# Layer-3 matmul parts at an even spacing that runs on into the next tile, with the second tile in front of the loop

## The chip, the cores and the metric

The kernel runs on 1 core of one Trainium2 chip. The metric is the device time of the kernel in microseconds (us), lower is better. All times below are in us unless marked ns.

## What is computed

The kernel gathers 40 embedding rows of 16 values for each of 1024 samples (x0, here `e`), runs three layers of a compressed interaction network, and then a dense network of three layers:

```python
x = x0
for k in (k0, k1, k2):                                  # each 128 x (40 or 128) x 40
    x = jnp.einsum('bhd,bmd,ohm->bod', x, x0, k)
    outputs.append(jnp.sum(x, axis=-1))                 # z1, z2, z3: 128 values a sample
h = jnp.concatenate([z1, z2, z3, dense_ctx], axis=1)
h = jnp.maximum(h @ W_top1 + b_top1, 0.0)
h = jnp.maximum(h @ W_top2 + b_top2, 0.0)
y = h @ W_top3
```

Only the sum over d of the third layer is needed. So z3 is made from G[h, m, b] = sum over d of x2[b, h, d] e[b, m, d], as z3 = sum over m of k2[:, m, :]^T G[:, m, b]. That is 40 matmuls, one for each m, and these are "the parts of the third layer".

## The kernel before, in words

The 1024 samples are 8 **tiles** of 128, a tile is 4 **groups** of 32, and a group is 4 **chunks** of 8. Each engine has a program of its own, and they meet at semaphores. Each walks the same raster: a tile is 160 **steps**, 40 in a group and 10 in a chunk (`in_steps`, L225). At a step the engine first does the side work whose table names this step, and then the step's bank work. The tables (`BLOCK_AT`, `PRODUCT_AT`, `Z3_AT` and so on, L57 to L88) are written by hand, and they are the order of each engine's queue: a wait holds everything behind it.

- **Bank work** is the second layer. At each step TensorE makes one bank of Y with three matmuls of 512 columns (L856, L857, L858), in a ring of 5 PSUM banks. Banks of even steps go to ScalarE, which scales them by columns of e in 4 instructions (L658), and GpSimd adds them up (L404, L408). Banks of odd steps go to VectorE, which folds them into `acc` in 4 instructions (L500). A bank is made again 5 steps later, so TensorE waits at step 6 for VectorE's fold of step 1, and at 26 for that of step 21 (L849).
- **TensorE's side work**: the first layer of the next group (`add_block`, L740, and L735 to L737 for three of its seven blocks), the transposes of `prep`, the product G at step 6 of each chunk (`make_G`, L752), and `z3_part(T - 1, m, pP)` (L764), one part of the third layer for the tile before. The parts are summed over m in the PSUM bank `pP`; the last one signals `z3_ps`.
- **VectorE's side work**: the sum of x2 at step 0 of each chunk (L484), products for the first layer (L457) at steps 1, 11, 21 and 31 of a group, `product_rest` (L464) at 9, 19 and 29, and x and z1 near the group's end.
- **ScalarE's side work**: copies of G (L614) at step 8 of a chunk, of eT (L589) at 22, of z2 (L620) at 20, the rounding of products (L609), and `copy_z3` (L626), which moves the finished sum from `pP` to `z3` and signals `z3_ready`. `z3_part` with m = 0 waits for that signal of the tile before.
- GpSimd also issues the gathers (L376), and SP all other DMAs.

In tile T the parts belong to tile T - 1. They stand at steps 24 + 33 m // 10: 24, 27, 30, 33, 37 in group 0, then 12 in group 1, 13 in group 2 and 10 in group 3, the last at 152. ScalarE copies the sum out at step 158. Tile 0 has none. In the last tile they stand one after another at steps 22 to 61, with the copy at 64, since from there on the bank `pP` belongs to the dense network. Its outputs for the earlier samples are `dense_output(n)`: four at steps 0, 5, 10 and 15, which need z3 of the tiles 0 to 5, and the others at 66 + 4n. ScalarE activates each two steps later. G has two halves, chosen by T % 2.

`all_tiles` (L235) writes out tile 0, then a hardware loop over tiles 1 to 6, then tile 7.

Of the kernel before, what the change touches and what calls it, by code (L numbers as in the profile page):

```python
# [7 lines left out]
B, M, D, H = 1024, 40, 16, 128  # L8
# [4 lines left out]
TILES = B // TILE_B  # L13
GROUPS = TILE_B // GROUP_B
# [12 lines left out]
GSTEPS = STEPS * CHUNKS  # L27
# [22 lines left out]
BESIDE = OUTPUTS * (len(PIECES) - 1)  # L50
# [26 lines left out]

SUM_X2, MAKE_G, COPY_G = 0, 6, 8

Z3_AT = [24 + 33 * m // 10 for m in range(M)]  # L80
Z3_AT_LAST = [22 + m for m in range(M)]
Z3_COPY, Z3_COPY_LAST = 158, 64
COPY_Z2 = 20
DENSE_FIRST = 4

LATE, IDLE = 2, 6
DENSE_AT = ([5 * n for n in range(DENSE_FIRST)]
            + [66 + 4 * n for n in range(BESIDE - LATE - DENSE_FIRST)])  # L88


def build(nc, ids, offs, table, ident_in, mask_in, k0a_in, k0b_in, k1_in, k2_in, w1_in, wide_hbm,
# [4 lines left out]
    with ctx:  # L96
# [63 lines left out]
        pP, pX1, pG = bank("pP"), bank("pX1"), bank("pG")  # L160
# [73 lines left out]

        def all_tiles(eng, tile):  # L235
            tile(0)
            with nc.Fori(1, TILES - 1, engines=bass.OrderedEngineSet([eng.engine]),
                         hint_back_edge=True) as t:
                tile(t)
            tile(TILES - 1)  # L240

        def is_tile(T, n):
            return isinstance(T, int) and T == n

        def is_late(T, g):
            return is_tile(T, 0) and g == 0
# [324 lines left out]
        def _(act):  # L571
# [46 lines left out]
            def copy_z2(T):  # L618
                act.wait_ge(g_copied, TILE_CHUNKS * (T + 1))
                act.activation(z2[:, bass.ds(T * TILE_B, TILE_B)],  # L620
                               G[:, bass.ds(T % 2, 1), M, :].rearrange("h one b -> h (one b)"),
                               ACT.Copy).then_inc(z2_ready, 1)

            def copy_z3(T, bank):
                act.wait_ge(z3_ps, T + 1)
                act.activation(z3[:, bass.ds(T * TILE_B, TILE_B)], bank[:, 0:TILE_B],  # L626
                               ACT.Copy).then_inc(z3_ready, 1)
# [17 lines left out]
            def group(T, g, nxt, zero, last):  # L645
                def bank_work(s):
                    c, i = divmod(s, STEPS)
                    if i % 2:
                        return
                    K = T * TILE_CHUNKS + g * CHUNKS + c  # L650
                    a = i // 2
                    done = ADDS * (K - 1) + max(a, 1)
                    if due(done):
                        act.wait_ge(add_done, done)
                    act.wait_ge(y_act, ABANKS * K + a + 1)
                    for q in range(BANK_M):
                        m = a * BANK_M + q
                        o = act.activation(scaled[:, a, q * H:(q + 1) * H],  # L658
                                           Y[s % RING][:, q * H:(q + 1) * H], ACT.Copy,
                                           scale=eT[:, g % 2, c, m:m + 1])  # L660
                    o.then_inc(act_done, 1)

                others = []
                for c in range(CHUNKS):
                    t = g * CHUNKS + c - 2
                    K = T * TILE_CHUNKS + t
                    if due(K + 1):
                        others.append((c * STEPS + COPY_G, lambda K=K, t=t: copy_G(
                            K, T if t >= 0 else T - 1, t % TILE_CHUNKS)))
                if not zero:  # L670
                    copy = Z3_COPY_LAST if last else Z3_COPY
                    if g == COPY_Z2 // GSTEPS:
                        others.append((COPY_Z2 % GSTEPS, lambda: copy_z2(T - 1)))
                    if g == copy // GSTEPS:
                        others.append((copy % GSTEPS, lambda: copy_z3(T - 1, pP)))
                if nxt:
                    others.append((PREP_COPY, lambda: copy_eT(T, g + 1)))
                    others.append((X_HIGH_LATE if is_late(T, g) else X_HIGH,
                                   lambda: x_high(T, g + 1)))
                    if not is_early(T, g + 1):  # L680
                        for k in range(len(SPLIT)):
                            others.append((ROUND_AT[k], lambda k=k: round_product(T, g + 1, k)))
                if last:
                    for n, at in enumerate(DENSE_AT):
                        if min((at + 2) // GSTEPS, GROUPS - 1) == g:
                            others.append((at + 2 - g * GSTEPS, lambda n=n: activate(n)))
                in_steps(bank_work, others)
# [19 lines left out]
        def _(pe):  # L707
# [48 lines left out]
            def z3_part(T, m, bank):  # L756
                if m == 0:
                    pe.wait_ge(g_copied, TILE_CHUNKS * (T + 1))
                    pe.wait_ge(tail_in, 96)
                    if due(T):  # L760
                        pe.wait_ge(z3_ready, T)
                    if is_tile(T, TILES - 2):
                        pe.wait_ge(mlp_act, DENSE_FIRST)
                a = pe.matmul(bank[:, 0:TILE_B], k2[:, m, :],  # L764
                              G[:, bass.ds(T % 2, 1), m, :].rearrange("h one b -> h (one b)"),
                              start=m == 0, stop=m == M - 1)
                if m == M - 1:
                    a.then_inc(z3_ps, 1)
# [91 lines left out]
            def group(T, g, nxt, zero, last):  # L860
                S = T * GROUPS + g

                def bank_work(s):
                    c, i = divmod(s, STEPS)
                    K = T * TILE_CHUNKS + g * CHUNKS + c
                    start = zero and g == 0
                    if i % 2 == 0:
                        if s == 0:
                            pe.wait_ge(xL_ready, S + 1)
                        if start and c == 0:  # L870
                            pass
                        elif start and c == 1 and i < RING:
                            wait_act_bank(K - 1, i // 2)
                        elif i < RING:
                            wait_dve_bank(K - 2, (i + RING) // 2)
                        else:
                            wait_dve_bank(K - 1, (i - RING) // 2)
                        bank(s, g % 2, c, i // 2).then_inc(y_act, 1)
                    elif not (start and c == 0):
                        if i < RING:  # L880
                            wait_act_bank(K - 1, (i + RING) // 2)
                        else:
                            wait_act_bank(K, (i - RING) // 2)
                        half, prior = (g % 2, c - 1) if c else ((g + 1) % 2, CHUNKS - 1)
                        bank(s, half, prior, ABANKS + i // 2).then_inc(y_dve, 1)

                others = []
                for c in range(CHUNKS):
                    t = g * CHUNKS + c - 2
                    K = T * TILE_CHUNKS + t  # L890
                    if due(K + 1):
                        prepared = S + 2 if nxt and c == PREP // STEPS else None
                        others.append((c * STEPS + MAKE_G, lambda K=K, t=t, p=prepared: make_G(
                            K, T if t >= 0 else T - 1, t % TILE_CHUNKS, p)))
                if not zero:
                    for m, at in enumerate(Z3_AT_LAST if last else Z3_AT):
                        if at // GSTEPS == g:
                            others.append((at % GSTEPS, lambda m=m: z3_part(T - 1, m, pP)))
                if nxt:
                    others.append((PREP, lambda: prep(T, g + 1)))  # L900
                    for j, at in enumerate(BLOCK_LATE if is_late(T, g) else BLOCK_AT):
                        others.append((at, lambda j=j: add_block(T, g + 1, j)))
                if last:
                    for n, at in enumerate(DENSE_AT):
                        if at // GSTEPS == g:
                            others.append((at % GSTEPS, lambda n=n: dense_output(n)))
                in_steps(bank_work, others)

            def tile(T):
                last = is_tile(T, TILES - 1)  # L910
                for g in range(GROUPS):
                    group(T, g, not (last and g == GROUPS - 1), is_tile(T, 0), last)
# [97 lines left out]
```

## Time and profile before

| | |
|---|---|
| median of 3 runs | 1317.11 us (1315.74 to 1317.6) |
| the profiled execution | 1317.84 us, its span 1316.0 us |
| TensorE matmul busy | 1271.8 us, 97% |
| VectorE busy | 1154.7 us, 88% |
| ScalarE busy | 858.9 us, 65% |
| GpSimd busy | 1019.3 us, 77% |
| granted TensorE clock | full (0.999 of 2.4 GHz) over the span |

How to read it: an engine's busy time is the union of its instructions. Matmuls are pipelined, so those of one line overlap with the next. The rows further down come from three views: windows (busy time of each engine in a stretch), waits (who waited for whom in a stretch), and the timeline (instructions of one engine in order of time, with the idle time in front of one in square brackets and who ended it). A window that starts at the second matmul (L857) of step 0 of a group and ends at that of the next group is the length of the group.

### The profile page before, as it was taken

The numbers are of one execution on the slowest core, as the hardware profiler recorded it, in microseconds if no ns is written. First come the engines' busy times: TensorE is split into PE (matmuls) and PEld (weight loads), VectorE is DVE, ScalarE is ACT, GpSimd is POOL, SyncE is SP. The second block draws the span as 40 slices with busy tenths as digits, with TensorE's granted clock in tenths as the row PEclk, the third lists the DMA queues.
The fourth block names the chain that finished last, engine by engine and source line by source line (L and its number), as shares of the span: only waits on it lengthen the run. The fifth ranks groups of instructions, "written<-read, shape, count | busy, mean of one in ns | idle before, by whom it ended". The sixth has DMA issues, their size and how long they took to land.

```text
span 1316.0 us, 26691 instructions
## 1 busy us (share of the span) xinstructions
PE 1271.8 (97%) x5632; PEld 989.4 (75%) x5632; DVE 1154.7 (88%) x3072; ACT 858.9 (65%) x2890; POOL 1019.3 (77%) x867
## 2 busy tenths in 40 slices
PE   1899999999999999999999999999999999999999
PEld 1577777777777777777777777777777777887777
DVE  3698899999999999999999999999999998877664
ACT  2566776666766667666766667666676666666562
POOL 7898888888888878888888878888788887653441
PEclk9999999999999999999999999999999999999999
DMA  6353222222222222222222222222222222220000
GB/s 188 87 188 94 54 67 71 71 59 63 63 49 59 68 71 64 61 59 50 58 68 71 63 60 59 49 59 68 71 64 61 58 52 56 69 55 16 4 4 2
DMA packets 136340, 84.03 MB, mean 64 GB/s; under 512 B 94175, under 2 KB 104671, under 8 KB 135968
## 3 DMA queue, kind: packets, MB, share of 16 engines
q1 hardware_dynamic: 125984, 80.28, 22.3%
q0 software_dynamic: 10240, 2.64, 2.7%
q14 instruction: 97, 0.79, 0.2%
q8 instruction: 19, 0.31, 0.1%
HBM read 76.31 MB, written 3.94 MB: 61 GB/s over the span
## 4 chain that ended last, share of the span: by engine, by line
PE 82%; DVE 10%; issue 5%; POOL 3%; DVEq 1%; DMA 1%; ACT 0%; SPq 0%; POOLq 0%
PE Y L856 19%; PE Y L858 19%; PE Y L857 19%; PE pX L740 8%; DVE acc L500 6%; PE pP L764 5%; PE pG L752 5%; DVE prod L457 2%; POOL rows L376 2%; PE pX L735 1%; PE pX L736 1%; PE pX L737 1%; DVE prodL L464 1%; PE pP L806 1%; PE pG L764 1%
## 5 line engine op out<-in xcount | busy, mean ns | idle before, releaser
L658 ACT ACTIVATE scaled<-Y,eT 128x128 f32<-128x128 f32 x2560 | 732.2, 371 | 406.3 <-PE Y L858 395.5
L500 DVE SCALAR_TENSOR_TENSOR acc<-Y,eT,acc 128x128 f32<-128x128 f32 x2560 | 700.8, 339 | 113.4 <-PE Y L858 97.8
L856 PE MATMUL Y<-k1H,xH 128*128 128x512 f32 x1280 | 596.0, 466 | 10.9 <-DVE acc L500 8.4
L408 POOL TENSOR_TENSOR acc<-acc,scaled 128x512 f32<-128x512 f32 x384 | 500.3, 1303 | 122.7 <-ACT scaled L658 113.4
L858 PE MATMUL Y<-k1H,xL 128*128 128x512 f32 x1280 | 502.9, 393 | 0.0
L857 PE MATMUL Y<-k1L,xH 128*128 128x512 f32 x1280 | 501.9, 392 | 0.0
L376 POOL DMA_INDIRECT rows<-in_table,idx x300 | 320.9, 1070 | 49.9 <-issue 25.0
L856 PEld LDWEIGHTS Y<-k1H,xH 128*128 128x128 f32 x1280 | 241.5, 189 | 93.6 <-DVE acc L500 27.8
L857 PEld LDWEIGHTS Y<-k1L,xH 128*128 128x128 f32 x1280 | 242.4, 189 | 70.7 <-issue 31.8
L858 PEld LDWEIGHTS Y<-k1H,xL 128*128 128x128 f32 x1280 | 240.4, 188 | 55.2
L404 POOL TENSOR_TENSOR acc<-scaled 128x512 f32<-128x512 f32 x128 | 167.8, 1311 | 91.3 <-ACT scaled L658 90.1
L457 DVE TENSOR_TENSOR prod<-prod,eRep 120x512 f32<-120x512 f32 x224 | 177.5, 824 | 7.3 <-DMA prod<-e 7.2
L740 PE MATMUL pX<-prod,w 120*128 120x512 f32 x280 | 143.8, 597 | 3.3 <-DVE prod L457 3.3
L484 DVE TENSOR_REDUCE x<-acc 128x128 f32<-128x512 f32 x128 | 138.1, 1079 | 5.5
L764 PEld LDWEIGHTS pP<-G,k 128*128 128x128 f32 x560 | 105.4, 188 | 29.0
L464 DVE TENSOR_TENSOR prodL<-prod,prodH 120x512 fp32r<-120x512 f32 x84 | 122.1, 1453 | 0.0
L764 PE MATMUL pP<-G,k 128*128 (+1 forms) x560 | 107.1, 272 | 0.0
L752 PE MATMUL pG<-eBlk,x 128*128 128x328 f32 x256 | 91.5, 438 | 1.1 <-issue 0.5
L740 PEld LDWEIGHTS pX<-prod,w 120*128 120x128 f32 x280 | 52.1, 190 | 18.5 <-DVE prod L457 6.9
L614 ACT ACTIVATE G<-pG 128x328 f32 (+1 forms) x128 | 59.2, 462 | 5.6 <-PE pG L752 5.6
L752 PEld LDWEIGHTS pG<-eBlk,x 128*128 128x128 f32 x256 | 47.8, 188 | 12.1 <-DVE x L484 1.1
L609 ACT ACTIVATE prodH<-prod 120x512 fp32r<-120x512 f32 x84 | 54.2, 646 | 0.0
(81 smaller groups left out, 455.5 us busy)
## 6 DMA issues: line engine op xcount, KB each, us to landing
prod<-e SPq DMA_DIRECT2D x224, 240.0 KB
eRep<-e SPq DMA_DIRECT2D x32, 240.0 KB
rows<-in_table,idx POOLq DMA_INDIRECT x300
eBlk<-eT SPq DMA_DIRECT2D x256, 10.0 KB
e<-rows SPq DMA_DIRECT2D x192, 20.0 KB
G<-in_k SPq DMA_DIRECT2D x1, 2560.0 KB, 11.5
mixed<-e SPq DMA_DIRECT2D x64, 40.0 KB
k<-in_k SPq DMA_DIRECT2D x1, 2560.0 KB
```

The lines of the kernel that those rows point to most:

```text
L376: pool.indirect_dma_start(rows[:, half, q, :], None, table, bass.IndirectOffsetOnAxis(which, 0)).then_inc(gathered[half], 16)
L404: pool.tensor_tensor(total, scaled[:, 0, :], scaled[:, 1, :], ALU.add).then_inc(add_done, 1)
L408: pool.tensor_tensor(total, total, scaled[:, i, :], ALU.add).then_inc(add_done, 1)
L457: dve.tensor_tensor(prod[:, j, :], prod[:, j, :], eRep[:, g % 2, :], ALU.mult).then_inc(prod_ready, 1)
L500: dve.scalar_tensor_tensor(total, Y[s % RING][:, q * H:(q + 1) * H], eT[:, g % 2, c, m:m + 1], total, ALU.mult, ALU.add).then_inc(stt_done, 1)
L658: o = act.activation(scaled[:, a, q * H:(q + 1) * H], Y[s % RING][:, q * H:(q + 1) * H], ACT.Copy, scale=eT[:, g % 2, c, m:m + 1])
L740: pe.matmul(pX1[:, :], w0[:, j, :], prod[:, j, :], start=j == 0, stop=j == BLOCKS - 1).then_inc(prod_used, 1)
L752: pe.matmul(pG[:, 0:GCOLS], x2[:, t % 2, :], eBlk[:, c, :, :].rearrange("n b m -> n (b m)"), start=True, stop=True).then_inc(g_ps, 1)
L764: a = pe.matmul(bank[:, 0:TILE_B], k2[:, m, :], G[:, bass.ds(T % 2, 1), m, :].rearrange("h one b -> h (one b)"), start=m == 0, stop=m == M ...
L856: pe.matmul(y_, xH[:, half, x], k1H[:, w], start=True, stop=False)
L857: pe.matmul(y_, xH[:, half, x], k1L[:, w], start=False, stop=False)
L858: return pe.matmul(y_, xL[:, half, x], k1H[:, w], start=False, stop=True)
```

## The change

The parts now stand at steps 24 + 4m, counted from the start of the tile that follows theirs: 34 of them below 160, and the last 6 in the next tile, at its steps 0, 4, ..., 20. The copy of the sum moves to step 22 of that next tile. `z3_steps(T)` and `z3_copies(T)` list what a tile runs. Tile 1 has no left-over parts, so it is written out in front of the loop, which now runs over tiles 2 to 6. The last tile runs the 6 left-over parts of tile 5 at steps 0 to 5 and copies at 7, then the 40 of tile 6 at 24 to 63, with the copy at 66. The first four dense outputs move from steps 0, 5, 10, 15 to 8, 12, 16, 20, and the others from 66 + 4n to 68 + 4n.

```diff
-Z3_AT = [24 + 33 * m // 10 for m in range(M)]
-Z3_AT_LAST = [22 + m for m in range(M)]
-Z3_COPY, Z3_COPY_LAST = 158, 64
+Z3_AT = [24 + 4 * m for m in range(M)]
+Z3_NEXT = sum(at < GROUPS * GSTEPS for at in Z3_AT)
+Z3_AT_LAST = [24 + m for m in range(M)]
+Z3_COPY, Z3_COPY_NEXT, Z3_COPY_LAST = 22, 7, 66
...
-DENSE_AT = ([5 * n for n in range(DENSE_FIRST)]
-            + [66 + 4 * n for n in range(BESIDE - LATE - DENSE_FIRST)])
+DENSE_AT = ([8 + 4 * n for n in range(DENSE_FIRST)]
+            + [68 + 4 * n for n in range(BESIDE - LATE - DENSE_FIRST)])
...
         def all_tiles(eng, tile):
             tile(0)
-            with nc.Fori(1, TILES - 1, engines=bass.OrderedEngineSet([eng.engine]),
+            tile(1)
+            with nc.Fori(2, TILES - 1, engines=bass.OrderedEngineSet([eng.engine]),
                          hint_back_edge=True) as t:
...
+        def z3_steps(T):
+
+            if is_tile(T, 0):
+                return []
+            last = is_tile(T, TILES - 1)
+            rest = [] if is_tile(T, 1) else [
+                (m - Z3_NEXT if last else Z3_AT[m] - GROUPS * GSTEPS, T - 2, m)
+                for m in range(Z3_NEXT, M)]
+            return rest + ([(Z3_AT_LAST[m], T - 1, m) for m in range(M)] if last else
+                           [(Z3_AT[m], T - 1, m) for m in range(Z3_NEXT)])
+
+        def z3_copies(T):
+
+            if is_tile(T, TILES - 1):
+                return [(Z3_COPY_NEXT, T - 2), (Z3_COPY_LAST, T - 1)]
+            return [] if is_tile(T, 0) or is_tile(T, 1) else [(Z3_COPY, T - 2)]
...
-                if not zero:
-                    copy = Z3_COPY_LAST if last else Z3_COPY
-                    if g == COPY_Z2 // GSTEPS:
-                        others.append((COPY_Z2 % GSTEPS, lambda: copy_z2(T - 1)))
-                    if g == copy // GSTEPS:
-                        others.append((copy % GSTEPS, lambda: copy_z3(T - 1, pP)))
+                if not zero and g == COPY_Z2 // GSTEPS:
+                    others.append((COPY_Z2 % GSTEPS, lambda: copy_z2(T - 1)))
+                for at, of in z3_copies(T):
+                    if at // GSTEPS == g:
+                        others.append((at % GSTEPS, lambda of=of: copy_z3(of, pP)))
...
-                if not zero:
-                    for m, at in enumerate(Z3_AT_LAST if last else Z3_AT):
-                        if at // GSTEPS == g:
-                            others.append((at % GSTEPS, lambda m=m: z3_part(T - 1, m, pP)))
+                for at, of, m in z3_steps(T):
+                    if at // GSTEPS == g:
+                        others.append((at % GSTEPS, lambda of=of, m=m: z3_part(of, m, pP)))
```

## Rows read from the trace of the kernel before

**Rows 1.** The page, busy time, share of the span and instructions of each engine.

```profile
PE 1271.8 (97%) x5632; PEld 989.4 (75%) x5632; DVE 1154.7 (88%) x3072; ACT 858.9 (65%) x2890; POOL 1019.3 (77%) x867
```

**Rows 2.** Windows, tile 4: length; PE, PEld, DVE, ACT, POOL busy; clock; DMA share, GB/s.

```profile
648.38:801.84 153.46, 152.33 (x674) 119.01 (x673) 144.79 (x385) 105.94 (x360) 127.42 (x109) 1.00 0.25 62
```

**Rows 3.** Windows: group 0 of tiles 1, 2, 3, then groups 1, 3 of tile 3.

```profile
189.05:227.70 38.65, 37.52 (x162) 28.74 (x160) 37.46 (x97) 26.98 (x92) 32.71 (x28) 1.00 0.25 62
342.48:380.08 37.60, 37.34 (x162) 28.74 (x160) 37.05 (x97) 27.06 (x93) 32.88 (x28) 1.00 0.25 63
494.92:533.60 38.68, 37.53 (x162) 28.74 (x160) 37.50 (x97) 27.07 (x93) 32.69 (x28) 1.00 0.25 61
533.60:571.99 38.39, 38.39 (x173) 30.23 (x172) 35.56 (x97) 26.35 (x90) 31.62 (x28) 1.00 0.25 61
...
610.38:648.38 38.00, 38.00 (x170) 29.79 (x168) 35.71 (x97) 26.13 (x90) 31.41 (x28) 1.00 0.25 62
```

**Rows 4.** Timeline of TensorE, tile 3 group 1: one part between two banks, then none.

```profile
562.27 0.39 PE L857 MATMUL Y<-k1L,xH 128*128 128x512 f32 x1
...
563.18 0.40 PE L857 MATMUL Y<-k1L,xH 128*128 128x512 f32 x1
...
563.88 0.39 PE L857 MATMUL Y<-k1L,xH 128*128 128x512 f32 x1
```

**Rows 5.** Waits (total, times, longest), tile 3: group 0 (two rows), group 1, group 3.

```profile
DVE acc L500 <- PE Y L858: 0.7, 2, 0.5
PE Y L856 <- DVE acc L500: 1.1, 2, 0.9
...
DVE acc L500 <- PE Y L858: 2.4, 4, 0.9
...
DVE acc L500 <- PE Y L858: 1.9, 5, 0.7
```

**Rows 6.** Timeline of TensorE: steps 6, 24, 26 (group 0), 26 (group 1), 6 (group 3).

```profile
500.61 0.50 PE L856 MATMUL Y<-k1H,xH 128*128 128x512 f32 x1 [0.24 <-DVE acc L500]
...
517.10 0.38 PE L764 MATMUL pP<-G,k 128*128 x2
...
520.33 0.50 PE L856 MATMUL Y<-k1H,xH 128*128 128x512 f32 x1 [0.91 <-DVE acc L500]
...
559.02 0.47 PE L856 MATMUL Y<-k1H,xH 128*128 128x512 f32 x1
...
616.10 0.47 PE L856 MATMUL Y<-k1H,xH 128*128 128x512 f32 x1
```

**Rows 7.** Timeline of VectorE: step 21 of groups 0 and 1, step 1 of group 3.

```profile
516.85 2.39 DVE L457 TENSOR_TENSOR prod<-prod,eRep 120x512 f32<-120x512 f32 x2
519.17 1.63 DVE L500 SCALAR_TENSOR_TENSOR acc<-Y,eT,acc 128x128 f32<-128x128 f32 x6
...
555.56 1.28 DVE L457 TENSOR_TENSOR prod<-prod,eRep 120x512 f32<-120x512 f32 x2
556.76 1.38 DVE L500 SCALAR_TENSOR_TENSOR acc<-Y,eT,acc 128x128 f32<-128x128 f32 x5
...
614.47 1.63 DVE L500 SCALAR_TENSOR_TENSOR acc<-Y,eT,acc 128x128 f32<-128x128 f32 x6
```

**Rows 8.** Timeline of GpSimd, at step 21 of tile 3's group 0.

```profile
517.21 1.48 POOL L404 TENSOR_TENSOR acc<-scaled 128x512 f32<-128x512 f32 x1 [0.17 <-ACT scaled L658]
```

**Rows 9.** Timeline of ScalarE, with one row of TensorE (L858), tiles 3, 6 and 7.

```profile
515.54 0.32 ACT L589 ACTIVATE eT<-pG 128x160 f32<-128x160 f32 x1
...
1108.04 0.31 ACT L626 ACTIVATE z<-pP 128x128 f32 x1
...
1110.51 0.39 PE L858 MATMUL Y<-k1H,xL 128*128 128x512 f32 x1
...
1111.00 1.14 ACT L658 ACTIVATE scaled<-Y,eT 128x128 f32<-128x128 f32 x4 [1.62 <-PE Y L858]
...
1138.82 1.40 ACT L658 ACTIVATE scaled<-Y,eT 128x128 f32<-128x128 f32 x5 [2.56 <-issue]
```

## The prediction

> **What bounds the kernel now.** I read the page's busy shares first: TensorE is busy 97% of the span, and a change that moves matmuls can win only what little it waits [rows 1]. So the question is where those waits lie. I cut tile 3 (494.92 to 648.38 us) into its four groups, at the second matmul of step 0 of each. A whole loop tile takes 153.46 us (tile 4, [rows 2]; tile 3 takes the same); the groups of tile 3 take 38.68, 38.39, 38.39 (the third repeats the second's row) and 38.00 [rows 3]. TensorE is busy for all of groups 1 and 3, but for only 37.53 of 38.68 us in group 0.
>
> Count the layer-3 parts in those windows, by the schedule. Group 0's window has 6 (steps 24 to 37, and the one of step 40 in front of the next bank), groups 1 and 2 have 12 each, group 3 has 10. One part between two banks costs TensorE about 0.22 us: the second matmuls of three banks stand 0.91 us apart with a part between and 0.70 without [rows 4]; 0.225 fits the four windows. Without parts a TensorE-bound group is then 38.39 - 12 x 0.225 = 35.69, or 38.00 - 10 x 0.225 = 35.75; I take 35.7. Group 0 should last 35.7 + 6 x 0.225 = 37.05 and lasts 38.68: **1.63 us are stall**. Tile 1's group 0 has the same (38.65), tile 2's only 37.60 - 37.05 = 0.55 [rows 3].
>
> The waits say on whom. In group 0 TensorE waits 1.1 us for VectorE's fold, while VectorE waits for TensorE 0.7 us; in groups 1 and 3 TensorE waits for nothing of VectorE's, and VectorE waits 2.4 and 1.9 us [rows 5]. The places are steps 6 and 26: gaps of 0.24 and 0.91 us in front of the first matmul of the bank [rows 6]. These banks reuse the Y bank that VectorE folds at steps 1 and 21, where a reduction and two products stand ahead of the fold in its queue. At step 21 the products take 2.39 us, the fold starts at 519.17, lasts about 1.0, and TensorE starts 0.16 later, at 520.33 [rows 6, 7]. In group 1 the same two products take 1.28, the fold starts at 556.76 and TensorE needs the bank only at 559.02 [rows 6, 7]: counting to the start of the next matmul there are 2.26 us where 1.16 is the blocked case, so 1.1 to spare. At step 6 of group 3 it is 614.47 to 616.10, so 0.47 to spare [rows 6, 7].
>
> So in steps 0 to 23, which carry no part, TensorE runs ahead of VectorE, uses up its ring and waits; in the rest VectorE has 1.9 to 2.4 us a group to spare.
>
> **The change part by part.** *Spread.* No part is added or taken away: 280 in the main run before and after. Now one stands at every fourth step, 34 in the tile and 6 in steps 0 to 20 of the next: 10 in each group. A TensorE-bound group lasts 35.7 + 10 x 0.225 = 37.95, a tile 151.8 against 153.46. For this, VectorE must keep up. Its own time in a group is the length less its waits: 38.39 - 2.4 = 36.0 in group 1, 38.00 - 1.9 = 36.1 in group 3, 38.68 - 0.7 = 38.0 in group 0, where it lost time to the long products and to its own lateness. With 36.1 it has 1.85 us a group to spare. Locally, group 3 is already the new density: parts at 3, 6, ..., 19, 22 and 26. The new steps 36, 0 and 4 ahead of bank 6 stand against its 39 (of the group before), 3 and 6, so its 0.47 to spare carries over or falls by one part, to 0.25. Between bank 17 and bank 26 the new group has parts at 20 and 24, where group 1 had 20, 23 and 26: 1.1 less one part leaves 0.85. I take no stall in tiles 2 to 6, with 0.3 us a tile as the upper bound.
>
> *By tile.* Tile 1 carries 34 parts instead of 40: -1.35 us. Its group 0 still has nothing before step 24, so it keeps its stall (0); VectorE leaves that group late, and the thinner parts may cost 0.1 at step 6 of group 1. Tile 2: -0.55. Tiles 3 to 6: 4 x -1.63 = -6.5. Tile 7 takes 6 parts more: +1.35.
>
> *The handover in tile 7.* Parts of tile 5 run at its steps 0 to 5, ScalarE copies them out at 7, and the first dense output needs that copy and the bank pP at TensorE's step 8. Before, the copy lay at step 158 of tile 6 and was done when dense began. ScalarE does the copy behind the four products of bank 6. After the third matmul of a bank ScalarE starts 0.49 us later (1110.51 to 1111.00), the four take 1.14 and a copy 0.31 [rows 9]: 1.94 us. TensorE has only the rest of bank 6 (0.23) and bank 7 (0.69): it stands idle for about 1.0, and 0.16 for the signal, so **+1.1**. Queued behind that wait is everything of TensorE, so it is paid in full; VectorE and GpSimd only wait with it. Bounds: 0, if ScalarE's order turns out looser, and 1.3.
>
> *The later dense slots* move by 2 steps (66 + 4n to 68 + 4n). The first still has 2 steps between z3's copy and itself, as before. Each output waits for the activation two steps earlier. Now some slots (8 to 12, 28 to 32, 36 to 40 of a group) have four bare banks between them, 2.75 us, against a product-copy-activate time of 0.49 + 1.14 + 0.5 after a bank whose third matmul starts 0.46 in: 2.6, and about 0.3 more where a copy of G stands in the queue too. 0 to 0.2 at each of 2 or 3 places: I take +0.3, bounds 0 and 0.8.
>
> *The handover in the loop.* The copy is at ScalarE's step 22, and part 0 of the next set at TensorE's 24, where the wait is new. ScalarE works off the queue in time there: the copy of eT, also of step 22, starts at 515.54 [rows 9], so z3's copy would take that place and end by 515.9; TensorE's step 24 was at 517.10, after the 3 banks 21 to 23 and a block. 1.2 us to spare, cost 0. If ScalarE ran later by more, each us would be paid once a tile. The copy of eT behind it is delayed by 0.31, and its reader (the product G of step 26) stands 3 us later. The first write of G into the half that the late parts read is at ScalarE's step 28, behind the copy.
>
> *Tile 1 written out.* Same instructions, with constants in place of registers. Parts in the written-out tile 7 cost what they cost in the loop, so nothing on TensorE. No DMA moves and SP and POOL keep their order. After the loop's end ScalarE and VectorE each show one gap put down to issue, 2.56 us for ScalarE at about step 26 [rows 9], and none at the back edges. Tile 7's dense work covers it. It can fall elsewhere now; beside the wait at step 8 it would cost up to 2.5, beside group 0's dense work nothing. The Trainium skill ("Runtime: NRT & Kernel Launch", Instruction fetch mechanics) says that a taken branch breaks sequential prefetch, which makes straight-line code the safe form; the single gap after the loop fits it, and the back edges without a gap do not ask for any saving here.
>
> **Sum.** -1.35 + 0.1 - 0.55 - 6.5 + 1.35 + 1.1 + 0.3 = -5.55 us. The profiled execution took 1317.84 us for a span of 1316.0; the median of the runs is 1317.11, so 0.7 lower. From the profiled one: 1312.3; from the median: **1311.6**.
>
> **The rivals.** (A) *The stall only shrinks.* VectorE's products collide with GpSimd's additions: in group 0 the two products of 2.39 us stand beside a GpSimd addition that began at 517.21 and took 1.48 [rows 7, 8], and in tile 2 the same two were short and its stall 1.1 us smaller. If one such collision of 1.1 us comes ahead of bank 26 once a tile, the 0.85 to spare leave 0.25 of stall, 1.3 over 5 tiles; ahead of bank 6, the 0.25 to spare leave 0.85, 4.3 over 5 tiles. Time 1312.9 to 1315.9. Against it: groups 1 to 3 hold this alignment in every loop tile, and show none. The Trainium skill ("SBUF — State Buffer", on the shared port pair) gives the rule: a VectorE operation with two SBUF inputs and a GpSimd operation lock each other out for a whole instruction. The stretched products agree. By that rule alone any new timing re-deals the collisions, which is this rival.
>
> (B) *The issue gap hits the handover*: +2.5, so 1314.1, with the rest as forecast.
>
> (C) *Slower: every group becomes VectorE-bound, like group 0.* It decides where VectorE's own time passes 37.95 us a group; at 36.1 that takes two lost collisions of 1.1 us in each group (38.3). All groups would then last 38.68: a tile 154.7, +1.26 in tiles 3 to 6 (5.0), +2.3 in tile 2, +1.3 in tile 1, and +1.35 + 1.4 in tile 7: +11, 1328. For it: group 0 shows that regime. Against it: groups 1 to 3 wait for TensorE at lengths near the new one, group 3 at 38.00.
>
> (D) *Tile 1 recovers its own stall too or the handover costs nothing*: -6.6 to -8, 1309.1 to 1310.5.
>
> **How the numbers follow.** Forecast (1310.3 to 1313.0) 0.62, D 0.10, A 0.13, B 0.05, C or any other slower way 0.10. The range 1309.2 to 1315.2 holds the forecast, nearly all of D, B and most of A. A measurement of this kernel can tell about 0.2%, 2.6 us, from no change: faster means below 1314.5. Faster: 0.62 + 0.10 + 0.04 + half of A, 0.06, = 0.82; same 0.09; slower 0.09.
>
> **What would show it.** Windows of tiles 3 to 6: four groups of 37.9 to 38.0 us and a tile of 151.8, the gaps ahead of banks 6 and 26 gone, VectorE's waits near 1.8 us in each group. Tile 1 near 152.1 with its gaps in group 0 kept. In tile 7 one TensorE wait of about 1 us, for ScalarE's z3 copy at the first dense output. Wrong if the tile stays above 153, if the waits for folds reappear at other steps, or if TensorE waits for ScalarE at step 24 of each tile.

## The result, and the profile after

The changed kernel takes 1308.48 us (median of 6 runs, 1306.93 to 1311.0) beside 1317.36 for the kernel before (6 runs). The ratio is 0.9936, 95% interval 0.9927 to 0.9946, so **8.4 us faster** (7.1 to 9.6). The forecast was 5.55 us faster with a range of 1309.2 to 1315.2: right in its sign and in where most of the gain lies, too small by a third, and the measured median lies below the range.

The profiled execution of the changed kernel took 1311.0 us, its span 1309.1, and started slowly: tile 1's group 0 begins at 190.62 us, against 189.05 in the trace of the kernel before. Over the traces of this study in which GpSimd does its whole work that start lies anywhere between 186.3 and 190.6 us, whichever kernel it is. So I compare from the start of tile 1 on: 1316.0 - 189.05 = 1126.95 us before, 1309.1 - 190.62 = 1118.48 after, 8.47 less, which agrees with the timed runs.

Line numbers are shifted by 20 or 21: L856 to L858 are now L876 to L878, L764 is L784, L500 is L521, L457 is L478, L658 is L679, L626 is L647. The windows, cut as in [rows 2, 3]: group 0 of tiles 1, 2, 3, groups 1 and 3 of tile 3, and the whole of tile 4. Columns: length, busy time of TensorE matmul, TensorE weight load, VectorE, ScalarE, GpSimd, then clock and DMA.

```profile
190.62:228.96 38.34, 37.26 (x159) 28.50 (x158) 37.56 (x97) 26.77 (x92) 33.02 (x28) 1.00 0.25 62
342.64:380.54 37.90, 37.90 (x170) 29.80 (x169) 35.70 (x97) 26.69 (x93) 31.81 (x28) 1.00 0.26 63
494.22:532.11 37.89, 37.89 (x170) 29.78 (x168) 35.90 (x97) 26.62 (x92) 32.04 (x28) 1.00 0.26 63
532.11:570.00 37.89, 37.89 (x169) 29.79 (x168) 35.93 (x97) 26.37 (x90) 32.02 (x28) 1.00 0.26 62
...
607.89:645.79 37.90, 37.90 (x170) 29.79 (x168) 36.04 (x97) 26.38 (x90) 31.95 (x28) 1.00 0.26 62
...
645.79:797.36 151.57, 151.57 (x673) 119.17 (x672) 143.55 (x385) 105.74 (x359) 127.79 (x109) 1.00 0.26 62
```

All groups of a loop tile are now equal, and TensorE is busy for the whole of each. A tile takes 151.57 us instead of 153.46. Tile 1's group 0, whose first 24 steps still have no parts, keeps its stall.

The waits of TensorE over the whole span (total, times, longest):

```profile
PE Y L876 <- DVE acc L521: 3.1, 5, 1.1
...
PE pP L820 <- ACT z L647: 0.5, 1, 0.5
```

The waits for VectorE's folds were 8.4 us in 14 places and are 3.1 in 5, of which only two lie behind tile 0, in tile 1's group 0 (banks 6 and 26). The second row is new: the first dense output of tile 7, waiting for ScalarE's copy of z3, which started at 1109.32 and took 0.34:

```profile
1109.87 0.67 PE L820 MATMUL pP<-z,w 128*128 128x256 f32 x2 [0.48 <-ACT z L647]
```

How close the loop tiles come to that wait: VectorE, then TensorE, tile 3's group 0, around the folds of steps 1 and 21 and the banks 6 and 26. They answer to [rows 6, 7].

```profile
498.31 1.89 DVE L521 SCALAR_TENSOR_TENSOR acc<-Y,eT,acc 128x128 f32<-128x128 f32 x7
...
516.19 1.28 DVE L478 TENSOR_TENSOR prod<-prod,eRep 120x512 f32<-120x512 f32 x2
517.39 1.89 DVE L521 SCALAR_TENSOR_TENSOR acc<-Y,eT,acc 128x128 f32<-128x128 f32 x7
```

```profile
499.53 0.64 PE L876 MATMUL Y<-k1H,xH 128*128 128x512 f32 x1
...
518.98 0.65 PE L876 MATMUL Y<-k1H,xH 128*128 128x512 f32 x1
```

From the start of the fold to the bank there are 1.22 us at bank 6 and 1.59 at bank 26, where 1.16 is the blocked case. So 0.06 and 0.43 us to spare. It holds, but at bank 6 only just.

Where the 8.47 us came from, by the starts of the tiles (L857, now L877, of step 0):

| stretch | before | after | forecast of the difference | measured |
|---|---|---|---|---|
| tile 1 | 153.43 | 152.02 | -1.25 | -1.41 |
| tile 2 | 152.44 | 151.58 | -0.55 | -0.86 |
| tiles 3 to 5 | 460.38 | 454.71 | -4.9 | -5.67 |
| tile 6 to the end | 360.70 | 360.17 | +1.1 | -0.53 |
| sum | 1126.95 | 1118.48 | -5.6 | -8.47 |

Tile 6 by itself fell by 1.9 us (forecast 1.6), and tile 7 grew by about 1.4 (forecast 2.75).

### The profile page after: what moved, and what is told of

Read it like the earlier page. It is cut to its first block, busy times and chain, and to the rows that moved or that the text cites. A ratio compares the mean times of both kernels' runs of the same rounds, so it can differ in the third digit from the quotient of the medians.

```text
span 1309.1 us, 25812 instructions
## 1 busy us (share of the span) xinstructions
PE 1269.3 (97%) x5632; PEld 991.0 (76%) x5632; DVE 1149.7 (88%) x3072; ACT 857.8 (66%) x2890; POOL 1026.0 (78%) x867
## 4 chain that ended last, share of the span: by engine, by line
PE 90%; DVE 4%; POOL 3%; issue 2%; ACT 0%; DMA 0%; SPq 0%; POOLq 0%; ACTq 0%
PE Y L876 21%; PE Y L878 21%; PE Y L877 21%; PE pX L760 8%; PE pG L772 5%; PE pP L784 5%; DVE acc L521 2%; POOL rows L397 2%; PE pX L755 1%; PE pX L756 1%; PE pX L757 1%; DVE prod L478 1%; PE pP L826 1%; PE pG L784 1%; PE pP L820 1%
## 5 line engine op out<-in xcount | busy, mean ns | idle before, releaser
L679 ACT ACTIVATE scaled<-Y,eT 128x128 f32<-128x128 f32 x2560 | 732.0, 371 | 399.4 <-PE Y L878 384.0
L521 DVE SCALAR_TENSOR_TENSOR acc<-Y,eT,acc 128x128 f32<-128x128 f32 x2560 | 698.7, 339 | 111.1 <-PE Y L878 95.5
L876 PE MATMUL Y<-k1H,xH 128*128 128x512 f32 x1280 | 596.2, 466 | 5.6 <-DVE acc L521 3.1
L878 PE MATMUL Y<-k1H,xL 128*128 128x512 f32 x1280 | 502.8, 393 | 0.0
L877 PE MATMUL Y<-k1L,xH 128*128 128x512 f32 x1280 | 502.1, 392 | 0.0
L397 POOL DMA_INDIRECT rows<-in_table,idx x300 | 326.5, 1088 | 50.5 <-issue 26.1
L876 PEld LDWEIGHTS Y<-k1H,xH 128*128 128x128 f32 x1280 | 241.6, 189 | 84.7 <-DVE acc L521 22.8
L877 PEld LDWEIGHTS Y<-k1L,xH 128*128 128x128 f32 x1280 | 242.5, 189 | 72.5 <-issue 31.3
L878 PEld LDWEIGHTS Y<-k1H,xL 128*128 128x128 f32 x1280 | 240.6, 188 | 54.7
L478 DVE TENSOR_TENSOR prod<-prod,eRep 120x512 f32<-120x512 f32 x224 | 170.7, 794 | 7.1 <-DMA prod<-e 7.1
L760 PE MATMUL pX<-prod,w 120*128 120x512 f32 x280 | 144.5, 599 | 3.7 <-DVE prod L478 3.5
L784 PEld LDWEIGHTS pP<-G,k 128*128 128x128 f32 x560 | 105.4, 188 | 27.6
L784 PE MATMUL pP<-G,k 128*128 (+1 forms) x560 | 107.1, 272 | 0.0
L760 PEld LDWEIGHTS pX<-prod,w 120*128 120x128 f32 x280 | 48.8, 192 | 14.8 <-DVE prod L478 7.8
```

The lines of the kernel that those rows point to most:

```text
L397: pool.indirect_dma_start(rows[:, half, q, :], None, table, bass.IndirectOffsetOnAxis(which, 0)).then_inc(gathered[half], 16)
L478: dve.tensor_tensor(prod[:, j, :], prod[:, j, :], eRep[:, g % 2, :], ALU.mult).then_inc(prod_ready, 1)
L521: dve.scalar_tensor_tensor(total, Y[s % RING][:, q * H:(q + 1) * H], eT[:, g % 2, c, m:m + 1], total, ALU.mult, ALU.add).then_inc(stt_done, 1)
L679: o = act.activation(scaled[:, a, q * H:(q + 1) * H], Y[s % RING][:, q * H:(q + 1) * H], ACT.Copy, scale=eT[:, g % 2, c, m:m + 1])
L760: pe.matmul(pX1[:, :], w0[:, j, :], prod[:, j, :], start=j == 0, stop=j == BLOCKS - 1).then_inc(prod_used, 1)
L784: a = pe.matmul(bank[:, 0:TILE_B], k2[:, m, :], G[:, bass.ds(T % 2, 1), m, :].rearrange("h one b -> h (one b)"), start=m == 0, stop=m == M ...
```

## The experiments

**Only tile 1 written out.** Is any of the gain that of straight-line code?

```diff
             tile(0)
-            with nc.Fori(1, TILES - 1, ...
+            tile(1)
+            with nc.Fori(2, TILES - 1, ...
```

> The kernel before with tile 1 written out in front of the loop and nothing else. Theory (the whole gain is TensorE no longer running into VectorE's folds, and written-out code costs and gives nothing): no change, 0 +- 1 us to 1317.4, tile 1's group 0 keeps its 38.65 us, loop tiles stay at 153.46. Rival (straight-line code is what gave the extra 3 us that the forecast missed): -2 to -3 us, seen in tile 1 or at the end of the loop. The gap that ScalarE and VectorE show after the loop may move to another step.

Measured: 1316.45 us, ratio 1.0 (0.9991 to 1.001). Tile 1's group 0 took 38.55, tile 3 took 153.48. So no gain that a timed run can tell. But the trace has one difference of 0.8 us, in group 3 of tile 7: from its step 0 to the last bank, first the kernel before, then this one:

```profile
1251.14:1294.33 43.19, 42.59 (x200) 33.59 (x199) 30.45 (x96) 27.30 (x96) 21.85 (x17) 1.00 0.02 4
```

```profile
1248.88:1291.30 42.42, 42.35 (x200) 33.67 (x199) 30.48 (x96) 27.24 (x96) 21.89 (x17) 1.00 0.01 3
```

The kernel before has a gap ahead of the product G at step 26 there, which the profile puts down to no other engine; with tile 1 written out the same matmul follows at once:

```profile
1277.65 0.79 PE L752 MATMUL pG<-eBlk,x 128*128 128x328 f32 x2 [0.54 <-issue]
```

```profile
1274.46 0.39 PE L859 MATMUL Y<-k1H,xL 128*128 128x512 f32 x1
1274.69 0.71 PE L753 MATMUL pG<-eBlk,x 128*128 128x328 f32 x2
```

The changed kernel does not have it either (42.46 us for this stretch). That is -0.73 to -0.77 us, more than the 0.54 shown as idle, since the matmuls of a stream overlap and this one could not. The gap stands at this place in all four traces whose loop starts at tile 1 (0.43 to 0.54, also where VectorE is faster), and in none of the eight with tile 1 written out. So it hangs on how the code is laid out, not on the order of the work; what in the layout makes it is not shown. The Trainium skill ("Runtime: NRT & Kernel Launch", Instruction fetch mechanics) describes instructions fetched block by block ahead of the sequencer and says that the cost of crossing a block is mostly hidden; a gap with no releaser that moves with the code fits that, but no row here names the fetch.

**One product less ahead of the fold**, in the kernel before.

```diff
-PRODUCT_AT = [None, 1, 1, 11, 11, 21, 21]
+PRODUCT_AT = [None, 1, 3, 11, 13, 21, 23]
```

> The kernel before, parts as they were, but VectorE's second product at each of the steps 1, 11, 21 moved two steps later (3, 13, 23), so that one product instead of two stands ahead of the fold that TensorE's bank 5 steps on waits for. Theory 1 (the stall is the queue ahead of the fold at the moment when TensorE has run ahead in steps 0 to 23): that fold comes 0.65 to 1.2 us earlier, the gaps ahead of banks 6 and 26 of group 0 shrink to 0 to 0.4, a loop tile falls from 153.46 to about 152.2, in all -5 to -8 us, with the stalls of tiles 0 and 1 shrinking too. Theory 2 (VectorE as a whole is the bound of group 0, whatever the order of its work): the wait moves to another bank and the group stays near 38.6; 0 to -1 us.

Measured: 1316.69 us, ratio 1.0004 (0.9995 to 1.0014). Theory 1 missed. Group 0 of tile 3 even took 38.91 us:

```profile
493.90:532.81 38.91, 37.79 (x162) 28.65 (x160) 38.43 (x97) 26.97 (x93) 33.71 (x28) 1.00 0.25 61
```

The gap at bank 6 went, as theory 1 had it, but one of 1.01 stayed at bank 26. VectorE's rows say why: two products and a product_rest, each alone in the queue now, still took 1.7 to 2.1 us.

```profile
503.65 0.76 DVE L464 TENSOR_TENSOR prodL<-prod,prodH 120x512 fp32r<-120x512 f32 x1
...
506.60 0.67 DVE L457 TENSOR_TENSOR prod<-prod,eRep 120x512 f32<-120x512 f32 x1
...
511.99 2.10 DVE L464 TENSOR_TENSOR prodL<-prod,prodH 120x512 fp32r<-120x512 f32 x1
...
516.15 2.08 DVE L457 TENSOR_TENSOR prod<-prod,eRep 120x512 f32<-120x512 f32 x1
...
519.20 1.74 DVE L457 TENSOR_TENSOR prod<-prod,eRep 120x512 f32<-120x512 f32 x1
```

The same instructions take 0.67 and 0.76 us at other times. So the time is lost in VectorE's operations on two SBUF tensors, and putting the products apart only moved the stall to the other bank. What stretches them is for the next run to show.

**GpSimd's additions cut short**, in the kernel before and in the changed one. Both leave out columns 64 to 511 of every addition of GpSimd, and clear the accumulators once ahead of the first tile; all other work stays. Each ran once, so only their traces are read. This is the kernel before:

```diff
-    pool.tensor_tensor(total, scaled[:, 0, :], scaled[:, 1, :], ALU.add)
+    pool.tensor_tensor(total[:, 0:64], scaled[:, 0, 0:64], scaled[:, 1, 0:64], ALU.add)
...
-    pool.tensor_tensor(total, total, scaled[:, i, :], ALU.add)
+    pool.tensor_tensor(total[:, 0:64], total[:, 0:64], scaled[:, i, 0:64], ALU.add)
```

> The kernel before with GpSimd's additions cut from 512 columns to 64; the sums over the first half of the second layer are left incomplete, the order of all work stays. Theory 1 (the stall of group 0 is VectorE time lost where its operations on two SBUF tensors meet GpSimd's additions): VectorE's pairs of products at step 21 take 1.28 instead of 2.39, product_rest 0.7 instead of 1.0 to 2.4, the gaps ahead of banks 6 and 26 of group 0 go, group 0 of tiles 3 to 6 falls from 38.68 to 37.05 to 37.3, a loop tile to about 151.9. Theory 2 (VectorE's own work in steps 0 to 26 is too much for TensorE without parts): gaps stay at 0.5 or more, group 0 at 37.7 or more.

Measured (1301.03 us): groups 0 and 1 of tile 3, its group 3, and group 3 of tile 0, which has no parts at all:

```profile
484.83:521.86 37.03, 37.03 (x162) 28.90 (x161) 33.25 (x97) 26.97 (x93) 15.94 (x28) 1.00 0.26 64
521.86:560.25 38.39, 38.39 (x174) 30.24 (x172) 33.24 (x97) 26.29 (x90) 15.11 (x28) 1.00 0.25 62
598.64:636.63 37.99, 37.99 (x169) 29.79 (x168) 32.70 (x97) 26.04 (x90) 15.51 (x28) 1.00 0.25 62
145.60:181.22 35.62, 35.62 (x150) 27.56 (x149) 32.84 (x97) 26.32 (x90) 15.77 (x28) 1.00 0.27 67
```

Group 0 fell from 38.68 to 37.03 and nothing else in the tile moved: **the stall of 1.65 us is VectorE time lost against GpSimd's additions**. VectorE's busy time fell from 37.50 to 33.25, and the products of step 21 took 1.28:

```profile
505.21 1.28 DVE L460 TENSOR_TENSOR prod<-prod,eRep 120x512 f32<-120x512 f32 x2
```

The Trainium skill ("SBUF — State Buffer", SBUF: two separate sides) has the rule that a VectorE operation with two SBUF inputs and a GpSimd operation that reads SBUF lock each other out for a whole instruction. The 4.25 us of VectorE in this group and the two products agree. This trace also gives what I had to guess: a TensorE-bound group without parts lasts 35.62 us.

The same cut in the changed kernel:

> The changed kernel with the same cut of GpSimd's additions (the same sums left incomplete). Theory: its tiles 2 to 6 wait for nobody, so a faster VectorE gives nothing there: groups of 37.89 us as before the cut, VectorE's waits for TensorE growing from 1.4 to 3 us or more a group; only tiles 0 and 1, whose group 0 has no parts ahead of step 24, gain 1 to 3 us. Rival (small waits that the windows hide still sit in the 37.89): groups of 37.7 or less.

Measured (1300.79 us): group 0 of tile 3 took 37.89, with VectorE busy 33.01 instead of 35.90.

```profile
483.83:521.72 37.89, 37.89 (x169) 29.80 (x168) 33.01 (x97) 26.54 (x92) 15.76 (x28) 1.00 0.25 63
```

As the theory had it: the loop tiles of the changed kernel wait for nobody. Tile 1's group 0 fell from 38.34 to 36.75.

The two runs together size the cause. Their tile 1 begins at 181.22 and 181.83 us and their spans are 1299.2 and 1299.0, so from there on they take 1118.0 and 1117.2: with short additions the change is worth 0.8 us, where it is worth 8.47 with full ones. Some 7.6 of the 8.47 us are thus time that the full additions cost in the kernel before and that the change takes back.

**The parts at even places, but none run on.** The kernel before, the last six of the changed kernel's places put into group 3.

```diff
-Z3_AT = [24 + 33 * m // 10 for m in range(M)]
+Z3_AT = sorted([24 + 4 * m for m in range(M - 6)] + [137 + 4 * m for m in range(6)])
```

> The kernel before with the parts at 24 + 4m as in the change, but the last six, which run on in the change, put between the others of group 3 (17, 21, ..., 37 of it), the copy still at step 158. Theory: groups 1 and 2 are the changed kernel's, 37.89, group 3 with 15 parts lasts 39.0 to 39.1, group 0 still has its head of 24 steps without parts and its stall, 38.4 to 38.6: a tile of 153.2 to 153.6, no gain. Rival (the even spacing of 4 is what helps): a tile near 152. It also says what a part costs at these places: 10 parts took 38.00 in group 3 of the kernel before and 37.89 in the changed one.

Measured (one execution, 1314.66 us), the four groups of tile 3:

```profile
494.65:532.59 37.94, 37.01 (x159) 28.52 (x158) 36.94 (x97) 26.81 (x92) 32.79 (x28) 1.00 0.26 62
532.59:570.48 37.89, 37.89 (x169) 29.79 (x168) 36.01 (x97) 26.37 (x90) 32.00 (x28) 1.00 0.25 62
570.48:608.38 37.90, 37.90 (x170) 29.78 (x169) 35.93 (x97) 26.38 (x90) 31.97 (x28) 1.00 0.25 62
608.38:647.42 39.04, 39.04 (x179) 30.91 (x178) 35.66 (x97) 26.38 (x90) 31.28 (x28) 1.00 0.24 60
```

A tile of 152.77 us, 0.7 below the kernel before and below what I expected. Group 0 holds 5 parts, 35.62 + 5 x 0.227 = 36.76, and lasts 37.94: 1.2 of stall are left, at bank 26. The one at bank 6 is all but gone (the step ahead of it takes 1.30 us, and 1.24 where nothing is waited for). The head of this group is as bare as before, so what helped is most likely the crowded group 3, which keeps TensorE back just before it. Running on is what removes the rest. And a part's cost depends on its place: 10 parts make 37.89 - 35.62 = 2.27 us here and in the changed kernel, 0.227 each, while the 10 of the old group 3 make 2.38 and the 12 of group 1 make 2.77, 0.238 and 0.231 each. By tile: 153.46 - 1.65 = 151.81 before without its stall, 151.57 after, so **0.24 us a tile from the places alone**. Why the places differ isn't settled.

**Six parts later in the head**, in the changed kernel.

```diff
-Z3_AT = [24 + 4 * m for m in range(M)]
+Z3_AT = [24 + 4 * m if m < 34 else 170 + 2 * (m - 34) for m in range(M)]
```

> The changed kernel with the six left-over parts at steps 10, 12, ..., 20 of the next tile instead of 0, 4, ..., 20: each group still carries 10, but none stands ahead of bank 6 of group 0. In the changed kernel the fold that bank 6 waits for ends 0.22 us ahead of TensorE where 0.16 is the blocked case. Theory 1 (what counts is the work that TensorE has directly ahead of banks 6 and 26): two parts fewer ahead of bank 6, 0.44 us, so a gap for VectorE's fold comes back there, group 0 of tiles 2 to 6 grows from 37.89 to 38.2 to 38.4, +1.7 to +2.5 us in all. Theory 2 (it is the number of parts in a group that counts): no change, 37.89.

Measured: 1310.75 us, ratio 0.9953 (0.9939 to 0.9967), so most likely slower than the change's 0.9936, though the intervals touch. The trace is sharper. Tile 3's groups 0 and 3:

```profile
492.49:530.91 38.42, 38.36 (x172) 29.95 (x171) 35.63 (x97) 26.77 (x93) 32.10 (x28) 1.00 0.24 62
...
606.69:644.36 37.67, 37.67 (x168) 29.57 (x166) 35.83 (x97) 26.08 (x89) 31.81 (x28) 1.00 0.24 63
```

One part has moved from group 3's window to group 0's (11 and 9 instead of 10 and 10), 0.22 us, which my expectation had overlooked. The rest of the growth, 38.42 - 37.89 - 0.23 = 0.30, is the wait that came back at bank 6, and a tile lasts 151.87 instead of 151.57. Theory 1 in kind, at a smaller price: 1.5 us over five tiles.

**Half of the parts left out**, in the changed kernel.

```diff
 def z3_part(T, m, bank):
+    if m % 2 and m != M - 1 and not is_tile(T, TILES - 1) and not is_tile(T, TILES - 2):
+        return
```

> The changed kernel, leaving out 19 of the 40 parts (the odd m but the last) for the samples of tiles 0 to 5: the third layer's sum is incomplete there. 5 parts in a group, one more in group 0. Theory 1 (at 10 parts a group VectorE is only just ahead, and its own floor is the 37.4 us of tile 0's group 3, which has no parts): groups of 37.2 to 37.6 us, not 36.8, and gaps for folds at banks 6 or 26 in every group. Theory 2 (VectorE has the 1.85 us a group to spare that the forecast gave it): each part left out saves its 0.22 us, groups of 36.8, a tile of 147.4.

Measured (one execution, 1291.7 us), groups 0, 1 and 3 of tile 3:

```profile
485.57:522.81 37.24, 37.24 (x161) 28.82 (x160) 35.99 (x97) 26.55 (x92) 32.38 (x28) 1.00 0.24 64
522.81:559.87 37.06, 37.06 (x160) 28.59 (x159) 36.00 (x97) 26.32 (x90) 32.43 (x28) 1.00 0.25 64
...
596.90:634.80 37.90, 37.27 (x159) 28.51 (x158) 37.08 (x97) 26.30 (x90) 32.35 (x28) 1.00 0.25 62
```

Between the theories. Five parts should make 35.62 + 1.14 = 36.76; the groups take 37.0 to 37.1, and some 37.9. The missing 0.25 us is a wait at bank 6, whose step takes 1.50 instead of 1.24. The window counts it as busy, since the waits left between overlapping matmuls are short, but VectorE's fold and the bank that needs it stand 1.17 us apart, the blocked case. Group 1, VectorE and TensorE:

```profile
527.11 1.63 DVE L521 SCALAR_TENSOR_TENSOR acc<-Y,eT,acc 128x128 f32<-128x128 f32 x6
...
528.28 0.50 PE L878 MATMUL Y<-k1H,xH 128*128 128x512 f32 x1
```

Now and then a further wait at bank 26 adds 0.9 (the group of 37.90). The 1.85 us to spare of the forecast were not there: 1.1 us less of TensorE's work in a group was enough to bring waits back.

**ScalarE's copy one step earlier** in tile 7, in the changed kernel.

```diff
-Z3_COPY, Z3_COPY_NEXT, Z3_COPY_LAST = 22, 7, 66
+Z3_COPY, Z3_COPY_NEXT, Z3_COPY_LAST = 22, 6, 66
```

> The changed kernel with ScalarE's copy of tile 5's z3 in the last tile at step 6 instead of 7, so that it stands ahead of the four products of bank 6 in ScalarE's queue. In the changed kernel TensorE's step 8 of the last tile takes 3.70 us where a bank (0.69), a block (0.87) and a dense output (1.42) make 2.98. Theory: the missing 0.72 us is the wait for this copy, and the step falls to 2.98; with nothing else late, -0.7 us in all, a ratio to the kernel before of about 0.9930. Rival: the wait is for something else, such as ScalarE's own gap of 1.7 us at about step 4; the step keeps 3.3 to 3.7.

Measured: **1306.63 us**, ratio 0.9926 (0.9912 to 0.9939), the lowest ratio of all timed runs here, though its interval meets that of the change. Step 8 of tile 7 went from 3.70 to 2.97 us. ScalarE, then TensorE: the copy (L647) now ends before the block (L760) does, and the dense output (L820) follows at once.

```profile
1104.71 0.31 ACT L647 ACTIVATE z<-pP 128x128 f32<-128x128 f32 x1
1104.86 1.18 ACT L679 ACTIVATE scaled<-Y,eT 128x128 f32<-128x128 f32 x4
```

```profile
1104.75 1.02 PE L760 MATMUL pX<-prod,w 120*128 120x512 f32 x2
1105.61 0.60 PE L820 MATMUL pP<-z,w 128*128 128x256 f32 x2
```

**Tile 6 written out too**, in the changed kernel with the copy at 7.

```diff
-            with nc.Fori(2, TILES - 1, ...
+            with nc.Fori(2, TILES - 2, ...
                 tile(t)
+            tile(TILES - 2)
             tile(TILES - 1)
```

> The changed kernel (copy at step 7) with tile 6 written out too, behind the loop over tiles 2 to 5. ScalarE's gap of 1.73 us put down to issue, which came at step 4 of the first tile behind the loop, in front of the copy of z3, should now come near step 4 of tile 6. Theory: in the changed kernel this gap had pushed the products of bank 6 from 0.49 to 0.88 us behind TensorE's third matmul, so 0.4 of the 0.72 us of wait at step 8 of tile 7 were its doing: the step falls from 3.70 to about 3.3, and tile 6, where the copy at step 22 comes long after, loses nothing (groups of 37.89). Rival: the wait is the copy's place in the queue alone, 3.70 stays. The time moves by 0.4 us or less, too little to tell.

Measured: 1309.88 us, ratio 0.9946 (0.9931 to 0.9961). Step 8 of tile 7 fell to 3.27 us, as expected. So of the 0.72 us there, 0.43 were the doing of ScalarE's gap. In the changed kernel it reads:

```profile
1106.28 1.66 ACT L679 ACTIVATE scaled<-Y,eT 128x128 f32<-128x128 f32 x6 [1.73 <-issue]
```

But the gap, now in tile 6, did not pass for nothing, where I had expected that. It put ScalarE and then GpSimd late, GpSimd's additions met VectorE's products of step 11, and TensorE waited at bank 16; group 0 of tile 6 took 39.41. ScalarE, VectorE, GpSimd and TensorE in turn:

```profile
953.26 1.66 ACT L680 ACTIVATE scaled<-Y,eT 128x128 f32<-128x128 f32 x6 [1.84 <-issue]
...
959.57 3.79 DVE L479 TENSOR_TENSOR prod<-prod,eRep 120x512 f32<-120x512 f32 x2
...
961.06 1.75 POOL L426 TENSOR_TENSOR acc<-scaled 128x512 f32<-128x512 f32 x1
...
964.45 0.50 PE L877 MATMUL Y<-k1H,xH 128*128 128x512 f32 x1 [1.25 <-DVE acc L522]
```

That is rival A at work: two products that take 1.28 us alone took 3.79.

**The products apart in tile 0 only**, with the copy at 6.

```diff
+PRODUCT_APART = [None, 1, 3, 11, 13, 21, 23]
...
-    others.append(((PRODUCT_LATE if late else PRODUCT_AT)[j],
+    others.append(((PRODUCT_LATE if late else PRODUCT_APART if is_tile(T, 0) and g > 1
+                    else PRODUCT_AT)[j],
```

> The changed kernel with the copy at step 6 and, in groups 2 and 3 of tile 0 alone, VectorE's second product at 3, 13, 23 instead of 1, 11, 21. Those groups have no parts and run at VectorE's pace: 37.1 and 37.4 us in the changed kernel. With the products apart through the whole kernel they took 36.15 and 35.88, but group 1 of tile 0 and group 0 of tile 1 grew. Theory: the stalls of banks 6 and 26 in these two groups go, -1.5 to -2.5 us against the changed kernel with the copy at 6, about 1304.5 us, ratio about 0.991. Rival: VectorE is later at group 0 of tile 1 by what it was spared, the stall moves there, 0.

Measured: 1306.3 us, ratio 0.9927 (0.9913 to 0.9942), no different from the copy at 6 alone. Groups 2 and 3 of tile 0 fell to 36.35 and 35.90, but group 0 of tile 1 grew from 38.29 to 38.73, and group 1 of tile 0 took 38.52 against 37.09. That last one is not the edit's, which begins in group 2: other traces, of the kernel before among them, have it too. Whether the edit is worth anything stays open.

## Why the prediction was right or wrong

The measured time lies outside the range because one step failed above all: "no part is added or taken away", taken to mean that the parts cost the same wherever they stand and that only the stall can be won. The runs show 9.09 us a tile for the 40 parts at the new places, and 9.33 at the old ones. A second step, that writing out tile 1 gives TensorE nothing, put at 0 what was -0.75. The mechanism of the larger part, VectorE's late folds, was right.

**Where the stall lay and that the spread removes it: right.** The forecast took 1.63 us of stall in group 0; the run with short additions shows 1.65. It said that tiles 2 to 6 would have none; they have none. Tile 1 kept its own.

**How much VectorE would have to spare: wrong in size.** The forecast subtracted VectorE's waits from the group and got 1.85 us to spare, 0.25 to 0.47 at bank 6, 0.85 at bank 26. Measured: waits of 1.3 to 1.5 us a group, 0.06 at bank 6, 0.43 at bank 26. A pace that VectorE keeps in one alignment with GpSimd isn't its pace in another. It did no harm here, but rival A was nearer than its 0.13 says, and the run with half the parts met it.

**The cost of a part and of a bare group: off by 0.24 us a tile.** I fitted 0.225 a part and 35.7 a group to the old windows, and so got 151.8 for the new tile. In truth a bare group is 35.62, a part costs 0.231 to 0.238 at the old places and 0.227 at the new ones. For the old places the two errors cancel (151.8 without the stall, where 151.81 is measured); for the new ones they don't, and the tile takes 151.57. Most of the 1.5 us by which tiles 1 to 6 beat the forecast is this. Why the places differ stays open.

**The handover in tile 7: +1.1 forecast, +0.72 measured, and for partly wrong reasons.** I counted the rest of bank 6 and bank 7 as TensorE's cover and left out the first-layer block of step 8, which stands ahead of the dense output in the queue and adds 0.87 us. With it the wait should have been about 0.3, which is what remains once ScalarE's gap is moved (3.27 - 2.97 = 0.30). The other 0.43 came from that gap, which rival B named, at a far smaller price than its 2.5.

**The later dense slots: +0.3 forecast, about +0.4 measured: right, and for the reason given.** The forecast named the slots at step 40 of a group, where ScalarE's activation stands behind a copy of G. There, at steps 80 and 120 of tile 7, the step takes 2.3 us where a bank and a dense output make 2.1; over the other slots the changes even out. At step 80 TensorE's next matmul stands 0.35 us behind the last, instead of the usual 0.23, as it waits for an activation that ends at 1192.80 (TensorE, then ScalarE):

```profile
1192.51 0.39 PE L878 MATMUL Y<-k1H,xL 128*128 128x512 f32 x1
1192.86 0.70 PE L820 MATMUL pP<-z,w 128*128 128x256 f32 x2
...
1192.43 0.37 ACT L663 ACTIVATE mixed<-pP 1x256 f32<-1x256 f32 x1
```

The list of waits leaves out such short ones.

**Tile 1 written out: 0 forecast, about -0.75 measured**, by a gap of TensorE near the end that moved away with the code. The forecast had weighed such gaps on ScalarE and VectorE only; TensorE's stood in the trace of the kernel before as well.

Together: 1.5 in tiles 1 to 6, 0.75 from the gap and 0.4 from the handover, less 0.1 for the dense slots, make 2.55 of the 2.9 us that were missing. Another 0.2 is a matter of counting: the forecast moved six parts from tile 1 to tile 7, and by these windows five moved. The last 0.15 is not put to a cause. The range failed because its lower end held only the handover's saving, no error of the fit and no gap of TensorE. Rival D's figure (1309.1 to 1310.5) came nearest, but by luck: tile 1 kept its stall and the handover did cost time.

## What to carry to other kernels

If a bounding engine waits now and then for one that is nearly as busy, look at where its light stretches lie: movable work spread evenly over the whole period, across the loop's boundary too, can take the waits out without taking any work out, as it did here. When counting what covers a wait, write down every item of the queue between the two ends from the schedule, the same step's included. And when two engines stretch each other's instructions, price their pace in the new alignment with a margin, since a few tenths of a us decide whether the wait is there.

## What the runs showed that I had not expected

GpSimd's additions cost VectorE 4.25 us of each group 0 (37.50 to 33.25 busy) in a kernel where VectorE is busy for nearly all of it: a pair of products took 1.28 us without a collision, 2.39 in the kernel before and 3.79 after one gap of ScalarE had shifted GpSimd. That gap comes in the first tile behind the loop, 1.7 to 2.9 us on ScalarE: at step 4 in all traced kernels with the loop from tile 2 and the parts run on, near step 26 in the kernel before, and nowhere in the one with only tile 1 written out. The same 40 parts, matmuls of 128 columns, cost 9.33 us a tile at the old places and 9.09 at the new ones.
